# Where VectorE makes the next pair's first weight sums in a seven-product FFN

### What is the reference?

```python
def ffn(x, w1, s1, w2, s2, h1, t1, h2, t2, w3, s3):      # 1024 -> 4096 -> 4096 -> 4096 -> 1024
    lin = lambda x, w, s: einsum('bsi,oi->bso', x, w) * s
    h = silu(lin(x, w1, s1)) * lin(x, w2, s2)            # stage G, gated
    h = gelu(lin(h, h1, t1))                             # stage H1
    h = gelu(lin(h, h2, t2))                             # stage H2
    return lin(h, w3, s3)                                # stage W

x = x + 0.5 * ffn(layernorm(x), ...)
x = x + attn(layernorm(x), ...)      # minGRU scan and a gated MLP, 1024 -> 4096 -> 1024
x = x + 0.5 * ffn(layernorm(x), ...)
```

### What was edited?

The two sums S1 and S3 of the following pair were made in the slot of product 5, behind a wait for product 5. They are now made after g in the slot of product 6 in the stages H1 and H2, and at the end of VectorE's work in the slot of product 7 in stage W. Stage G is as it was. `follow` names the next pair, which can be the first of the next stage or unit.

```diff
@@ program_dve, stages H1, H2 and W @@
                             e.tensor_sub(a11, s1, a11).then_inc(dve.h, dve.inc(("S2", u, st, q)))
-                        elif p == 5:
-                            if follow(u, st, q) is not None:
-                                w.wait_ge(pe, pe.at(("P", u, st, q, 5)))
-                                dve_prep(e, w, *follow(u, st, q))
                         elif p == 2:
@@
                             e.tensor_add(bank[1], p5_t[0][:, :], bb).then_inc(
                                 dve.h, dve.inc(("g", u, st, q)))
+                            if follow(u, st, q) is not None and st != "W":
+                                dve_prep(e, w, *follow(u, st, q))
                         elif p == 7:
@@
                                 rt[:, :], src, col(v_s3, m), rt[:, :],
                                 ALU.mult, ALU.add).then_inc(dve.h, dve.inc(("W", u, m, t)))
                             i += 1
+                        if st == "W" and p == 7 and follow(u, st, q) is not None:
+                            dve_prep(e, w, *follow(u, st, q))
                         if st == "W":
                             next(job, None)
```

### What does the profiler show before the change?

How to read it: one execution, slowest core, us unless ns; L and a number is a source line. 1 busy time by engine, 2 the same in 40 slices (tenths; PEclk the granted TensorE clock), 3 DMA queues, 4 the chain that set the end, 5 groups by cost and what they waited for, 6 DMA issues and landing times.

```text
span 5909.8 us, 94054 instructions; the slowest of 8 cores (5824.4 to 5909.8 us)
## 1 busy us (share of the span) xinstructions
PE 5356.7 (91%) x35288; PEld 3465.2 (59%) x35288; DVE 2595.1 (44%) x3950; ACT 1288.6 (22%) x2421; POOL 1283.4 (22%) x1858
## 2 busy tenths in 40 slices
PE   8999979999969999979899998989999998989998
PEld 5565646556546666546566655656665555555655
DVE  7433348333358333342324733332383333653333
ACT  4211114111124111131222311111141111321111
POOL 5211125111146111121213411111251111431110
PEclk9999989999989999989999999999999999999999
DMA  8666687666778566678888766677866667766666
GB/s 125 114 115 115 118 137 122 115 114 117 136 126 154 113 121 113 125 151 173 148 150 143 120 116 115 118 139 137 144 120 113 115 115 126 137 114 113 116 115 124
DMA packets 225227, 744.58 MB, mean 126 GB/s; under 512 B 24976, under 2 KB 61968, under 8 KB 222480
## 3 DMA queue, kind: packets, MB, share of 16 engines
q0 software_dynamic: 180576, 662.82, 64.8%
q1 hardware_dynamic: 44208, 75.75, 4.4%
HBM read 1350.78 MB, written 42.02 MB: 236 GB/s over the span
## 4 chain that ended last, share of the span: by engine, by line
PE 56%; DMA 25%; DVE 10%; issue 7%; ACT 1%; POOL 0%; DVEq 0%; POOLq 0%; ACTq 0%; SPq 0%
PE pb L452 32%; DMA w<-p_h 17%; PE pb L414 13%; PE pb L358 8%; DMA w<-p_w 4%; DVE w L844 4%; DVE m L707 3%; PE pb L371 2%; DVE pb L848 2%; DMA x<-res 1%; PE pb L341 1%; DMA res<-x 1%; DMA xr<-xh 1%; DMA res<-xin 0%; DVE X L822 0%
## 5 line engine op out<-in xcount | busy, mean ns | idle before, releaser
L452 PE MATMUL pb<-X,w 128*128 128x342 bf16 x11520 | 1796.0, 315 | 254.3 <-DVE pb L848 254.2
L452 PEld LDWEIGHTS pb<-X,w 128*128 128x128 bf16 x11520 | 1139.2, 100 | 888.2 <-issue 290.2
L452 PE MATMUL pb<-Y,w 128*128 128x342 bf16 x9216 | 1413.7, 312 | 141.2 <-DVE pb L848 141.2
L452 PEld LDWEIGHTS pb<-Y,w 128*128 128x128 bf16 x9216 | 902.7, 99 | 635.7 <-issue 171.5
L912 POOL DMA_DIRECT2D w<-p_h x768 | 408.3, 534 | 2896.0 <-DVE pb L848 2079.5
L707 DVE TENSOR_TENSOR m<-w,w 128x2048 bf16<-128x2048 bf16 (+1 forms) x312 | 387.8, 1243 | 1163.5 <-DMA w<-p_h 893.8
L414 PE MATMUL pb<-z,w 128*128 128x342 bf16 x4608 | 709.3, 310 | 47.5 <-DVE tf L643 25.1
L414 PEld LDWEIGHTS pb<-z,w 128*128 128x128 bf16 x4608 | 447.3, 98 | 293.8 <-issue 67.8
L358 PE MATMUL pb<-z,w 128*128 128x342 bf16 x3072 | 460.1, 311 | 11.8 <-DVE z L652 11.7
L358 PEld LDWEIGHTS pb<-z,w 128*128 128x128 bf16 x3072 | 301.3, 98 | 170.1 <-issue 15.3
L854 DVE TENSOR_TENSOR f<-p,pb 128x342 f32<-128x342 f32 x216 | 110.5, 512 | 582.7 <-PE pb L452 582.7
(11 more groups left out here) (104 smaller groups left out, 3960.3 us busy)
## 6 DMA issues: line engine op xcount, KB each, us to landing
w<-p_h POOLq DMA_DIRECT2D x768, 512.0 KB, 7.7
w<-p_g POOLq DMA_DIRECT2D x192, 512.0 KB, 8.3
w<-p_w POOLq DMA_DIRECT2D x96, 512.0 KB, 9.7
w<-p_ag POOLq DMA_DIRECT2D x96, 512.0 KB, 7.3
w<-p_aw POOLq DMA_DIRECT2D x48, 512.0 KB, 7.1
x<-res SPq DMA_DIRECT2D x96, 171.0 KB, 13.0
res<-x SPq DMA_DIRECT2D x96, 171.0 KB, 12.8
w<-p_a POOLq DMA_DIRECT2D x24, 512.0 KB, 10.6
```

The source lines that it names most:

```text
L452: mm = e.matmul(bank[bk], wt[:, k * 128:(k + 1) * 128], src(OPERAND[p], k), start=(p in (1, 5) and k == 0), stop=(k == 15), skip_group_che ...
```

### What were the times without the change?

| what | value |
| --- | --- |
| time, median of 3 | 5864.15 us (5852.6 to 6052.06) |
| profiled execution: time, and span of the slowest core | 5911.32 us, 5909.8 us |
| spans of the 8 cores | 5824.4 to 5909.8 us |
| TensorE (PE) matmul busy | 5356.7 us, 91% |
| VectorE (DVE) busy | 2595.1 us, 44% |
| mean granted clock, slowest core | 0.969 |
| chain that ended last | PE 56%, DMA 25%, DVE 10%, issue 7% |
| load of an H quarter, issue to landing, median | 7.7 us |
| load of a W quarter, issue to landing, median | 9.7 us |

### What did the forecast say?

TensorE was taken to set the pace, interrupted by one wait of 395 us. 350 us gone and 30 us from the clock, less 5 to 10 us of other waits, took 5864 us to 5490 us, range 5430 to 5600 us.

### Did it help?

The kernel now needs 5.5% less time.

The kernel after takes 5551.46 us (median of 3, 5515.83 to 5979.29) against 5864.15 us: ratio 0.9446, with a 95% interval of 0.9309 to 0.9582, so it is faster by 4.2 to 6.9%.

A forecast was written before the change was run, and what follows sets the result against it.

The forecast's parts named there:

- The main cause: Before a pair's third product, TensorE waits for VectorE's output sum, tied to a weight load's landing plus about 4.2 us; 395.4 us.
- The place: Next pair's weight sums on VectorE: between the end of product 6 and their need lie four products, some 9.6 us.
- The step that said the output sum is freed of the load: On VectorE, the fourth sum and the output sum no longer wait for the next pair's last-quarter load; no work added or removed.
- 350 of 395 us go for good: TensorE's wait for VectorE's output sum before each pair's third product: 350 us of 395 us vanish for good.
- 5 to 10 us come back as other waits: On TensorE, 5 to 10 us of the removed wait for the output sum return as other waits.
- waits for loads in W: In the last stages, clock 0.89 and DMA share 0.85, part of the wait may stay as one for the loads themselves.
- 30 us from the clock: TensorE's clock, back at 1.00 where it works without a break, gives 30 us more.
- The sum: Whole kernel: 350 us gone, 30 us from the clock, 5 to 10 us back as other waits; 5864 us becomes 5490 us.
- The other side: Faster-due loads saturate the queue, TensorE waits at L452 on weight sums, clock lower: about 5880 us; no separate chance given.

### Why was the prediction right, and where it was not?

**The main cause was as predicted.** The prediction said that TensorE waited for the first output sum g of each pair because VectorE, working in order, stood at a weight load of the next pair and then made three weight sums before g. That is the cause of the gain: with two of these sums moved behind f, g no longer stands behind the load. The wait was 395.4 us of the slowest core before and 17.6 us after, and 357 of the 381 us that the cores gained on the mean lie in the stages H1 and H2, where most of it sat. With the move in H1 and H2 alone the kernel took 5555.02 us (5875.31 before on that chip), with the move in W alone 5861.11 us.

**What exactly the wait hung on** the runs sharpened. It is the time at which the whole row "load landed, S1, S3, S4, g" ends, against the end of product 6 plus product 4 behind it. With the old order and only a quarter of each pair's second load, VectorE stood 0.81 us a pair less at the loads and TensorE waited 0.89 us less (core 0). With only a quarter of the last load instead, VectorE stood 2.08 us less, the wait was down to 0.14 us a pair, and the H stages took 3193.4 us (3169.8 after the change). In the other direction, with the change made but the two sums put between product 6 and g, VectorE stood at the H loads for 9.4 us in all, and still the H stages took 3454.9 us (before, on the mean of all cores, 3526.7). So it was neither the load nor the work alone: the move took both out of g's way. The Trainium skill, TensorE: Matmul & The Clock Gate, Part 1 ("Architectural detail"), calls the queues of ScalarE and VectorE strict FIFO; the trace agrees: before the change S4, whose inputs were ready, started at 425.25, behind two sums of the next pair that had stood for a load until 422.78.

**The place was misread.** The prediction had the sums in the slot of product 6, directly behind g, with four products (9.6 us) until they are needed. They stand behind the second output sum, in the slot of product 7, with products 3 and 1 left. This was enough: in one pair of the trace S1 ends at 417.32 us and is read at 419.96. The step that said the output sum is freed of the load holds for both places, so the error cost the forecast nothing, but the slack is 2.6 us; directly behind g it would be about 7, an estimate (g ends at 411.56, S1 takes 1.22). That the place directly behind g would do as well wasn't tried.

**The term "350 of 395 us go for good" held in H1 and H2 and failed in W.** On one core (4) the wait for g was 295.7 us in the H stages and 99.9 us in W. In H 10.2 us are left of it. In W all waits of TensorE together were 112.1 us before and 99.8 us after: the wait for g was replaced by one for VectorE's output with the residual (L878), 81.5 us at L452 and 12.4 us at L358 on the slowest core, where before it was 2.3 us. The same came with the move in W alone. "5 to 10 us come back as other waits" was thus mis-sized by about 85 us. The prediction had named waits for loads in W as the risk, and meant the weights; it was the residual's load, and with 19 KB of its 171 KB the wait on the slowest core was still 55.4 us, so why it comes late stays open. W gained 18 us of 541.6; the last unit's W, with no unit behind it whose data are being fetched, went from 79.0 to 66.9 us.

**The term "30 us from the clock" was too small.** TensorE's busy time for the same 35288 matmuls went from 5356.7 to 5256.5 us, 100 us. The mean granted clock of core 4 went from 0.969 to 0.983; with half speed (1.2 GHz) as the only other level in the records of that core, that is 2 x 0.031 x 5909.8 = 366 us at half speed before and 2 x 0.017 x 5498.9 = 187 us after. Half of the difference, 90 us, is an estimate of what it is worth if TensorE had work all that time; so most of the 100 us is the clock, and what the rest is wasn't traced. In the H stages the clock is 1.00 throughout after the change. Before, it fell there 37 times on core 4, each time just after a wait of 2.0 to 4.4 us (55 waits were that long), and after none of the 126 shorter ones. Two stretches of that core (length, busy us of PE, PEld, DVE, ACT, POOL, clock, DMA share, GB/s), with a wait of 3.06 us in the first and of 1.53 us in the second, and the 48 matmuls behind the first wait, which took 7.21 us elsewhere:

```profile
370.00:380.00 10.00, 6.94 (x39) 4.05 (x38) 4.08 (x6) 1.21 (x3) 1.59 (x3) 0.83 0.50 86
420.00:430.00 10.00, 8.47 (x59) 5.42 (x58) 4.59 (x6) 1.09 (x2) 1.06 (x2) 1.00 0.31 48
```

```profile
373.58 8.58 PE L452 MATMUL pb<-X,w 128*128 128x342 bf16 x48 [3.06 <-DVE pb L848]
```

The same page of the Trainium skill, Part 1 ("What's actually happening"), says that the clock stands at half rate by default and that activity releases it; the trace agrees as far as it goes: 0.98 in H1 and H2 with the falls behind TensorE's longer waits, 1.00 without these waits.

**The sum** came out near because two misses offset each other. On the slowest cores TensorE stood idle for 5909.8 - 5356.7 = 553.1 us before and 5514.3 - 5256.5 = 257.8 us after, 295 us less where the prediction had some 343 (350 less 5 to 10), and the busy time gave 100 us where it had 30. Together that is the 395 us between the two profiled executions (5911.32 and 5515.83 us); the prediction had 374. That its 5490 us lies only 61 us below the median that came, inside the range of 5430 to 5600 us, is in part luck. The prediction also took its 374 us, read off an execution of 5911.32 us, from the median of 5864.15 us, which starts 47 us lower.

**The other side** (loads that saturate the queue, VectorE at them again, a lower clock) did not come: after the change VectorE's sum at L707 waits for no H load, a load lands in 7.2 us (7.7 before) while the rate in the H stages rose from 115 to 128 GB/s, and the granted clock rose.

### What carries over to other kernels?

An engine that works in order turns every wait into a wait of all that stands behind it: put what waits for a load, and has slack, behind what another engine waits for now. When the wait ahead of the busiest engine names a small instruction, read back over that engine's timeline to what it stood at before, and compare the end of the whole row with the time at which it is needed; here the wait shrank about one for one with it, until it was nearly used up. Sum up gains by stage, since a stage with a second wait just behind the first (here the residual in W) gives little back.

### What was not expected of the hardware?

Waits of a few us cost clock as well, but here only the longer ones of them did. Before the change, with waits of up to 4.4 us in the H stages, the clock there was 0.98, and TensorE's busy time in these stages of core 4 was 92 us longer than after (3252 against 3160 us). With the two sums between product 6 and g TensorE waited in every pair, 192 times on that core. 179 of these waits lay between 1 and 2 us, and the clock fell after none of them; it fell 12 times, each after one of the 13 longer ones (2.2 to 3.4 us), and the clock of the H stages was 0.99. The DMA engines' busy share in H1 and H2 rose from 0.62 to 0.81 while the rate rose only from 115 to 128 GB/s and the loads landed no later (7.7 and 7.2 us); in the last W a share of 0.89 with 168 GB/s went along with a TensorE busy for 64.09 of 65 us. So the share alone told little about whether loads would be late. And a residual load of 19 KB took 12.4 us where the full 171 KB took 13.3. The Trainium skill, DMA: Bandwidth & Descriptors, section "Queues, rings and completion order", says that a DMA engine goes round robin between the queues it has work for, switching at packet boundaries; a time that hardly depends on the transfer's own size would fit that, but no run here shows the order of the packets.
